# A gated cross-attention block on eight cores: more warm-up products on TensorE, and the position bias moved behind the values in the load queue

## The chip, the cores and the metric

The kernel runs on the 8 cores of one Trainium2 chip. Each core works on one of 8 batches by itself; all cores read the same weights from HBM and nothing is exchanged between them. The time is the device time of the slowest core in microseconds. The kernel before takes 150.16 us (median of 3 runs, 150.07 to 150.37).

## The reference

Per batch there are 128 tokens of width 512, a context of 128 rows of width 512, a byte mask, and two scalar gates. The block is a gated cross-attention with 32 heads of width 128 and a gated feed-forward part with eight small low-rank experts:

```
h   = rmsnorm(layernorm(x)) * ln_weight
q   = h @ w_q.T ; k = ctx @ w_k.T ; v = ctx @ w_v.T          # 32 heads of 128
s   = softmax(where(mask, q k^T + position_bias, -inf))      # one 128 x 128 bias a head
x1  = x + tanh(g_xattn) * (layernorm(x) + (s v) @ w_out.T)
y   = layernorm(x1)
out = x1 + tanh(g_ffn) * (y @ W_base.T + b_base + two experts chosen by a router, scaled by 2)
```

All of it is float32. The four attention weights of 8 MB each are read once by each core; the bias is 2 MB in all.

## The kernel before, in words

The five engines have programs written out by hand, tied by semaphores. The heads are taken in 8 groups of four. A group g has four weight blocks of 1 MB: KEY, QUERY, VALUE and OUTPUT. TensorE works in the order KEY g, transposed probabilities of g-1, QUERY g, attention of g-1, first half of VALUE g, scores g, second half of VALUE g, OUTPUT g-1; the last group has an order of its own, with `score_products(LAST)` ahead of its VALUE block. KEY and QUERY blocks are multiplied straight from `raw` (line 529, as float32, which TensorE runs as two passes, so the trace counts two matmuls for each product written in the code). VALUE and OUTPUT blocks are split first: ScalarE writes the upper part (line 306), VectorE the rest (line 388), and TensorE makes three passes (line 535). The first half of VALUE 0 alone is taken unsplit (line 550).

All loads are issued by SyncE on one queue, in the order of the list `BLOCKS`, into a ring of eight 1 MB slots (`raw`); the first three blocks are one DMA each (1024 KB), later ones two (512 KB). Ahead of a load that reuses a slot SyncE waits until the block that was there has been used (lines 204, 207 and 210). Position bias of a group, 256 KB, is issued by `load_bias` (lines 215 to 219) right after that group's KEY block, for group 0 after its QUERY block; from group 2 on it waits for the bias two groups back to have been used. GpSimd adds the mask to it (line 259, tile `bm`), and VectorE adds `bm` to the scores (line 407), after it has done the lower parts of VALUE g and OUTPUT g-1.

The start on TensorE (lines 605 to 613) is what the change touches:

```
            pe.wait_ge(zeros_ok, 1)
            keep_clock(WARM_UP, ps_o, zeros)
            pe.wait_ge(ident_ok, 1)
            pe.wait_ge(xs_ok, 1)
            for n in range(2):
                transposes(ps_xt[n], xs, xt_ps, PAIRS[n])
            pe.wait_ge(ctx_in, 16)
            stationary(KEY, 0)
            stationary(QUERY, 0)
```

`keep_clock` multiplies a tile by itself (zeros here) into a PSUM bank that nobody reads. `xs` is the normalised input, ready only after statistics on VectorE and GpSimd. `stationary(KEY, 0)` needs the context and the first weight block.

Of the kernel before, what the change touches and what calls it, by code (L numbers as in the profile page):

```python
# [25 lines left out]
EPS = 1e-5  # L26
SCALING = 32 / R
MASKED = 1e30
WARM_UP = 8


KEY, QUERY, VALUE, OUTPUT, BASE = range(5)
# [4 lines left out]
AT = {block: n for n, block in enumerate(BLOCKS)}  # L37
# [23 lines left out]
def split_count(n, piece):  # L61

    return sum((k, i) <= (n, piece) and (k, i) not in UNSPLIT for k in SPLIT for i in range(PIECES[k]))


def flamingo_block(nc, x, ctx_t, mask, small, bias, w_k, w_q, w_v, w_o, w_base, w_lora, w_up, b_base, out):
    weights = {KEY: w_k, QUERY: w_q, VALUE: w_v, OUTPUT: w_o}
    stack = ExitStack()
    with stack:
        def sb(name, shape, dt=F32):  # L70
            return stack.enter_context(nc.sbuf_tensor(name, shape, dt))

        def sem(name):
# [3 lines left out]
        zeros = sb("zeros", [P, P])  # L77
# [50 lines left out]
        ps_k, ps_q, ps_v, ps_s, ps_pt, ps_at, ps_o, ps_free = [  # L128
            stack.enter_context(nc.psum_tensor(f"bank{n}", [P, W], F32)) for n in range(8)]
# [38 lines left out]
        def cols(k):  # L168
            return slice(P * k, P * k + P)

        def chunks(n, piece, pieces=PIECES):
            size = DC // pieces[n]
            return slice(size * piece, size * piece + size)
# [21 lines left out]
        @block.sync  # L195
        def _(sp):
            def load(n, piece):
                kind, g = BLOCKS[n]
                own = chunks(n, piece, LOADS)
                before = n - RAW_RING  # L200
                if before >= 0 and piece == 0:
                    if before == AT[VALUE, 0]:

                        sp.wait_ge(block_used, before + 1)
                    elif before in SPLIT:

                        sp.wait_ge(lower_ok, split_count(before, PIECES[before] - 1))
                    else:

                        sp.wait_ge(block_used, before + 1)  # L210
                whole = w_base if kind == BASE else weights[kind][g]
                src = whole[:, W * own.start:W * own.stop].rearrange("p (c n) -> p c n", n=W)
                sp.dma_start(raw[:, n % RAW_RING, own, :], src).then_inc(raw_in[n % RAW_RING][piece], 16)  # L213

            def load_bias(g):
                if g >= 2:

                    sp.wait_ge(bm_ok, g - 1)
                sp.dma_start(bias_sb[:, g % 2, :, :], bias[g, :, :, :]).then_inc(bias_in[g % 2], 16)  # L219

            sp.dma_start(x_sb[:, :], x).then_inc(x_in, 16)
            sp.dma_start(ctx_raw[:, :, :], ctx_t).then_inc(ctx_in, 16)
            load(0, 0)
            sp.dma_start(small_sb[:, :], small).then_inc(small_in, 16)
            sp.dma_start(mask8[:, :], mask).then_inc(mask_in, 16)
            for n in range(1, len(BLOCKS)):
                for piece in range(LOADS[n]):
                    load(n, piece)
                kind, g = BLOCKS[n]
                if n == AT[QUERY, 0]:  # L230
                    load_bias(0)
                if kind == KEY:
                    load_bias(g)
                    if g == BB_WITH:
                        sp.dma_start(bb[:, :], b_base).then_inc(bb_in, 16)  # L235
            sp.dma_start(lora_w[:, :, :].rearrange("p c n -> p (c n)"), w_lora).then_inc(lora_in, 16)
            sp.dma_start(up_w[:, :], w_up).then_inc(up_in, 16)

            sp.wait_ge(y_ok, 1)
            sp.dma_start(out[:, HALVES[0]], y_sb[:, HALVES[0]]).then_inc(stored, 16)  # L240
            sp.wait_ge(stored, 16 * len(HALVES))
# [272 lines left out]
        def _(pe):  # L514
            def keep_clock(n, bank, tile):
                for _ in range(n):
                    pe.matmul(bank[:, 0:P], tile[:, :], tile[:, :], start=True, stop=True)

            def stationary(kind, g):

                n = AT[kind, g]
                dst, tokens = (ps_q, xt) if kind == QUERY else (ps_k, ctx_raw)
                for c in range(DC):
                    if c % (DC // PIECES[n]) == 0:
                        wait_loaded(pe, n, c * PIECES[n] // DC)
                    if (kind, g) == (QUERY, 0):
                        pe.wait_ge(xt_ok[c // 2], c % 2 + 1)
                    for h in range(GH):
                        mm = pe.matmul(dst[:, cols(h)], raw[:, n % RAW_RING, c, cols(h)], tokens[:, c, :],  # L529
                                       start=c == 0 and h == 0, stop=c == DC - 1 and h == GH - 1, skip_group_check=True)  # L530
                mm.then_inc(block_used, 1)
# [26 lines left out]
            def transposes(dst, src, done, part=(0, GH)):  # L558
                for k in range(*part):
                    last = pe.transpose(dst[:, cols(k)], src[:, cols(k)], ident[:, :])  # L560
                last.then_inc(done, 1)
# [43 lines left out]
# [3 lines that stand above are left out]
            pe.wait_ge(xs_ok, 1)  # L608
            for n in range(2):
                transposes(ps_xt[n], xs, xt_ps, PAIRS[n])  # L610
            pe.wait_ge(ctx_in, 16)
            stationary(KEY, 0)
            stationary(QUERY, 0)
# [113 lines left out]
```

## Time and profile before

| what | value |
|---|---|
| median of the runs | 150.16 us |
| the profiled execution, own time | 151.06 us |
| its slowest core (2), first to last instruction | 149.5 us |
| the quickest core (6) of it | 145.4 us |
| TensorE busy on core 2 | 136.8 us (92%) |
| VectorE, ScalarE, GpSimd busy | 74.3, 74.0, 16.8 us |
| HBM read by core 2 | 38.05 MB |

How to read it: times are in microseconds from the start of a core's span. A row of the timeline gives start, duration, engine, line, operation, the tile written and the tiles read, and how many instructions were merged; in brackets stands how long the engine was idle before and what ended that. "SPq" is SyncE's instruction stream, most of it the issuing of DMAs. A busy TensorE is not a TensorE at its peak.

### The profile page before, as it was taken

Reading aid. Unit: us, or ns where it says so; the run is one execution under the profiler, and the core shown is the slowest. Engines: PE = TensorE matmul, PEld = TensorE weight load, DVE = VectorE, ACT = ScalarE, POOL = GpSimd, SP = SyncE. Lnnn points to the kernel's source line nnn. Section 1 sums busy time; section 2 is a strip of 40 time slices with the busy share of each in tenths; the row PEclk is TensorE's granted clock in tenths of the full one; section 3 lists DMA queues with packets and bytes.
Section 4 is the critical chain, followed back from the end, with each engine's and each line's share of the span. In section 5 each row is a group of like instructions: output and inputs, shape, how many; then the busy total and the mean of one; then the engine's idle time right before and its main releaser. Section 6 shows DMA issues by size and latency. Waiting matters only on the chain.

```text
span 149.5 us, 2743 instructions; the slowest of 8 cores (145.4 to 149.5 us)
## 1 busy us (share of the span) xinstructions
PE 136.8 (92%) x941; PEld 124.1 (83%) x941; DVE 74.3 (50%) x108; ACT 74.0 (49%) x152; POOL 16.8 (11%) x36
## 2 busy tenths in 40 slices
PE   6369999999999999899999899999999996999792
PEld 6259979997999889888998699989998995877681
DVE  0331034187406744395336822772377237959872
ACT  0512145493529453673457256924782479765310
POOL 2312303000300053000300120003000200000100
PEclk9955999999999999999999999999999999999999
DMA  4999999999999999999999999999999997100002
GB/s 93 267 279 313 363 202 313 344 319 199 297 391 308 227 273 332 357 226 267 396 287 306 325 352 330 212 331 328 310 357 353 332 252 302 75 2 2 0 4 70
DMA packets 11534, 38.49 MB, mean 257 GB/s; under 512 B 1536, under 2 KB 1792, under 8 KB 11136
## 3 DMA queue, kind: packets, MB, share of 16 engines
q1 hardware_dynamic: 11376, 38.18, 82.5%
q8 instruction: 8, 0.13, 0.3%
q10 hardware_dynamic: 144, 0.13, 0.3%
q14 instruction: 6, 0.05, 0.1%
HBM read 38.05 MB, written 0.26 MB: 256 GB/s over the span
## 4 chain that ended last, share of the span: by engine, by line
SPq 37%; PE 36%; DMA 14%; issue 5%; DVE 3%; ACT 2%; DVEq 0%; ACTq 0%
SPq L213 33%; PE bank L535 14%; PE bank L529 14%; DMA raw<-in_w_o 14%; SPq L219 3%; PE bank L579 2%; PE bank L568 2%; PE bank L560 2%; DVE split L388 2%; ACT split L306 1%; SPq L235 1%; PE bank L651 1%; DVE y_sb L511 1%; DVE x L464 1%; PE bank L667 0%
## 5 line engine op out<-in xcount | busy, mean ns | idle before, releaser
L388 DVE TENSOR_TENSOR split<-raw,split 128x1024 fp32r<-128x1024 f32 (+1 forms) x34 | 40.4, 1193 | 46.0 <-ACT split L306 45.3
L306 ACT ACTIVATE split<-raw 128x1024 fp32r<-128x1024 f32 (+1 forms) x34 | 34.9, 1031 | 13.7 <-DMA raw<-in_w_v 9.0
L529 PEld LDWEIGHTS bank<-ctx_raw,raw 128*128 128x128 f32 x256 | 32.1, 205 | 1.9 <-issue 1.4
L529 PE MATMUL bank<-ctx_raw,raw 128*128 128x128 f32 x256 | 32.3, 289 | 1.0 <-DMA raw<-in_w_k 1.0
L529 PE MATMUL bank<-xt,raw 128*128 128x128 f32 x256 | 29.9, 275 | 0.0
L529 PEld LDWEIGHTS bank<-xt,raw 128*128 128x128 f32 x256 | 29.2, 192 | 0.0
L535 PE MATMUL bank<-split,ctx_hl 128*128 128x512 f32 x90 | 24.4, 408 | 0.6 <-DVE split L388 0.6
L323 ACT ACTIVATE p_sb<-p_sb,nmax 128x128 f32<-128x128 f32 x32 | 12.5, 391 | 20.1 <-DVE nmax L410 20.1
L535 PE MATMUL bank<-split,at_hl 128*128 128x512 f32 x84 | 21.3, 397 | 0.9 <-DVE split L388 0.9
L259 POOL TENSOR_TENSOR bm<-bias_sb,mneg 128x512 f32<-128x512 f32 x8 | 10.2, 1275 | 92.0 <-DMA bias_sb<-in_bias 92.0
L535 PEld LDWEIGHTS bank<-split,at_hl 128*128 128x128 f32 x84 | 15.4, 188 | 5.1 <-issue 2.0
L535 PEld LDWEIGHTS bank<-split,ctx_hl 128*128 128x128 f32 x90 | 15.9, 189 | 3.7 <-issue 0.8
L315 ACT ACTIVATE kt_sb<-bank 128x512 f32<-128x512 f32 x8 | 4.8, 597 | 16.2 <-PE bank L529 16.2
L568 PEld LDWEIGHTS bank<-kt_sb,qt_sb 128*128 128x128 f32 x64 | 8.3, 191 | 2.5 <-issue 2.0
L568 PE MATMUL bank<-kt_sb,qt_sb 128*128 128x128 f32 x64 | 8.5, 276 | 1.3 <-ACT qt_sb L315 1.3
L579 PE MATMUL bank<-pt_sb,v_sb 128*128 128x128 f32 x64 | 8.7, 277 | 0.3 <-ACT pt_sb L315 0.3
L579 PEld LDWEIGHTS bank<-pt_sb,v_sb 128*128 128x128 f32 x64 | 7.9, 192 | 0.7 <-issue 0.7
L420 DVE SCALAR_TENSOR_TENSOR p_sb<-p_sb,allowed,rinv 128x512 f32<-128x512 f32 (+1 forms) x9 | 7.6, 849 | 0.9
L417 DVE RECIPROCAL rinv<-sums 128x4 f32<-128x4 f32 (+1 forms) x9 | 1.6, 174 | 12.9 <-ACT p_sb L323 12.9
L315 ACT ACTIVATE qt_sb<-bank 128x512 f32<-128x512 f32 x8 | 4.7, 584 | 3.0 <-PE bank L529 3.0
L410 DVE TENSOR_REDUCE nmax<-p_sb 128x4 f32<-128x512 f32 (+1 forms) x9 | 5.6, 627 | 0.9
L399 DVE TENSOR_TENSOR at_hl<-bank,at_hl 128x512 fp32r<-128x512 f32 (+1 forms) x9 | 5.6, 627 | 0.8 <-ACT at_hl L315 0.8
(84 smaller groups left out, 90.5 us busy)
## 6 DMA issues: line engine op xcount, KB each, us to landing
raw<-in_w_o SPq DMA_DIRECT2D x16, 512.0 KB, 20.3
raw<-in_w_k SPq DMA_DIRECT2D x14, 512.0 KB, 20.2
raw<-in_w_q SPq DMA_DIRECT2D x14, 512.0 KB, 20.9
raw<-in_w_v SPq DMA_DIRECT2D x14, 512.0 KB, 20.0
bias_sb<-in_bias SPq DMA_DIRECT2D x8, 256.0 KB, 19.6
raw<-in_w_k SPq DMA_DIRECT2D x1, 1024.0 KB, 7.7
raw<-in_w_q SPq DMA_DIRECT2D x1, 1024.0 KB, 10.7
raw<-in_w_v SPq DMA_DIRECT2D x1, 1024.0 KB, 13.1
```

The source lines that it names most:

```text
L213: sp.dma_start(raw[:, n % RAW_RING, own, :], src).then_inc(raw_in[n % RAW_RING][piece], 16)
L259: pool.tensor_tensor(bm[:, g % 2, :, :], bias_sb[:, g % 2, :, :], spread, ALU.add).then_inc(bm_ok, 1)
L306: act.activation(part_of(n, piece, 0), raw_of(n, piece), ACT.Copy).then_inc(upper_ok, 1)
L315: act.activation(dst, src, ACT.Copy).then_inc(done, 1)
L323: last = act.activation(p_sb[:, cols(k)], p_sb[:, cols(k)], ACT.Exp, bias=nmax[:, k:k + 1], accum_out=sums[:, k:k + 1])
L388: ve.tensor_tensor(part_of(n, piece, 1), raw_of(n, piece), part_of(n, piece, 0).bitcast(F32), ALU.subtract).then_inc(lower_ok, 1)
L399: ve.tensor_tensor(at_hl[:, 1, own], ps_at_of[n][:, own], at_hl[:, 0, own].bitcast(F32), ALU.subtract).then_inc(at_lo_ok, 1)
L420: ve.scalar_tensor_tensor(own, own, allowed[:, 0:1], rinv[:, heads].unsqueeze(2).to_broadcast([P, part[1] - part[0], P]), ALU.mult, ALU.mu ...
L529: mm = pe.matmul(dst[:, cols(h)], raw[:, n % RAW_RING, c, cols(h)], tokens[:, c, :], start=c == 0 and h == 0, stop=c == DC - 1 and h == GH ...
L535: mm = pe.matmul(dst, left[a], right[b], start=first and n == 0, stop=last and n == 2, skip_group_check=True)
L568: last = pe.matmul(ps_s_of[n][:, cols(h)], qt_sb[:, cols(h)], kt_sb[:, cols(h)], start=True, stop=True)
L579: last = pe.matmul(ps_at_of[n][:, cols(h)], v_sb[:, cols(h)], pt_sb[:, cols(h)], start=True, stop=True)
```

## The change

The warm-up at the start grows from 8 to 12 products of `zeros`, five more are put behind the transposes of the input and ahead of the wait for the context, and the bias of every group is issued behind that group's VALUE block (the load of `b_base`, which goes with group 3's bias, moves along).

```diff
-WARM_UP = 8
+WARM_UP = 12
+KEEP_UP = 5
...
                 kind, g = BLOCKS[n]
-                if n == AT[QUERY, 0]:
-                    load_bias(0)
-                if kind == KEY:
+                if kind == VALUE:
                     load_bias(g)
                     if g == BB_WITH:
                         sp.dma_start(bb[:, :], b_base).then_inc(bb_in, 16)
...
             for n in range(2):
                 transposes(ps_xt[n], xs, xt_ps, PAIRS[n])
+
+            keep_clock(KEEP_UP, ps_o, zeros)
             pe.wait_ge(ctx_in, 16)
             stationary(KEY, 0)
```

## Rows read from the trace of the kernel before

**Rows 1.** Spans and mean granted TensorE clock of the cores.
```profile
core 2: 149.5 us, clock 0.977
...
core 4: 148.6 us, clock 1.000
...
core 6: 145.4 us, clock 0.975
```

**Rows 2.** The span of core 2 in 40 slices, DMA share in tenths.
```profile
DMA  4999999999999999999999999999999997100002
```

**Rows 3.** Timeline of core 2, the start on TensorE: start, duration, work, idle before.
```profile
1.48 3.49 PE L517 MATMUL bank<-zeros 128*128 128x128 f32 x16 [1.48 <-DVE zeros L423]
...
7.18 0.55 DVE L429 TENSOR_SCALAR xs<-x_sb,mv,scales 128x512 f32<-128x512 f32 x1 [1.65 <-POOL scales L273]
...
7.87 1.01 PE L560 MATMUL bank<-ident,xs 128*128 128x128 f32 x4 [2.90 <-DVE xs L429]
...
9.86 6.16 PE L529 MATMUL bank<-ctx_raw,raw 128*128 128x128 f32 x32 [0.98 <-DMA raw<-in_w_k]
...
15.86 3.74 PE L529 MATMUL bank<-xt,raw 128*128 128x128 f32 x32
```

**Rows 4.** Stretches of core 2: busy of PE, PEld, DVE, ACT, POOL; clock, DMA, GB/s.
```profile
10.00:11.00 1.00, 1.00 (x5) 1.00 (x6) 0.80 (x3) 0.72 (x3) 0.39 (x2) 0.50 1.04 296
...
16.00:17.00 1.00, 1.00 (x12) 1.00 (x11) 0.00 (x0) 0.60 (x1) 0.57 (x1) 1.00 0.99 410
```

**Rows 5.** Timeline of TensorE on core 1: the transposes.
```profile
7.41 0.63 PE L560 MATMUL bank<-ident,xs 128*128 128x128 f32 x4 [2.38 <-DVE xs L429]
```

**Rows 6.** Timeline of core 2, SyncE: the issues of QUERY 0 and VALUE 0.
```profile
3.40 0.44 SPq L213 DMA_DIRECT2D raw<-in_w_q  x1
...
4.93 0.62 SPq L213 DMA_DIRECT2D raw<-in_w_v  x1
```

**Rows 7.** DMA issues of core 2: count, size, us from issue to landing.
```profile
raw<-in_w_q SPq DMA_DIRECT2D x1, 1024.0 KB, 10.7
raw<-in_w_v SPq DMA_DIRECT2D x1, 1024.0 KB, 13.1
```

**Rows 8.** What SyncE's queue waited for longest on core 2: us, times, longest.
```profile
SPq L239 <- DVE y_sb L511: 29.1, 1, 29.1
```

**Rows 9.** Timeline of GpSimd on core 2: first row group 1's bias, last group 7's.
```profile
23.30 1.27 POOL L259 TENSOR_TENSOR bm<-bias_sb,mneg 128x512 f32<-128x512 f32 x1 [6.73 <-DMA bias_sb<-in_bias]
...
115.62 1.28 POOL L259 TENSOR_TENSOR bm<-bias_sb,mneg 128x512 f32<-128x512 f32 x1 [13.57 <-DMA bias_sb<-in_bias]
```

**Rows 10.** Timeline of TensorE on core 2: KEY 1, 6 and 7, and two waits.
```profile
23.44 3.73 PE L529 MATMUL bank<-ctx_raw,raw 128*128 128x128 f32 x32
...
63.64 1.64 PE L535 MATMUL bank<-split,ctx_hl 128*128 128x512 f32 x6 [0.65 <-DVE split L388]
...
83.18 2.98 PE L535 MATMUL bank<-split,at_hl 128*128 128x512 f32 x12 [0.72 <-DVE split L388]
...
100.91 3.73 PE L529 MATMUL bank<-ctx_raw,raw 128*128 128x128 f32 x32
...
115.81 3.73 PE L529 MATMUL bank<-ctx_raw,raw 128*128 128x128 f32 x32
```

**Rows 11.** Chain of core 2 in order of time: the piece ahead of 83.18.
```profile
59.50 21.02 DMA raw<-in_w_o
```

**Rows 12.** Timeline of core 2 in the last group, ScalarE, TensorE and VectorE.
```profile
124.07 1.06 ACT L306 ACTIVATE split<-raw 128x1024 fp32r<-128x1024 f32 x1 [0.29 <-DMA raw<-in_w_o]
...
125.76 1.13 PE L568 MATMUL bank<-kt_sb,qt_sb 128*128 128x128 f32 x8 [1.32 <-ACT qt_sb L315]
...
126.62 0.42 DVE L407 TENSOR_TENSOR p_sb<-bank,bm 128x256 f32<-128x256 f32 x1 [0.16 <-PE bank L568]
```

**Rows 13.** Timeline of TensorE on core 4: its last wait for a split.
```profile
83.62 2.98 PE L535 MATMUL bank<-split,at_hl 128*128 128x512 f32 x12 [0.64 <-DVE split L388]
```

**Rows 14.** Timeline of TensorE on core 2, after the attention: products like the warm-up's.
```profile
137.34 1.72 PE L517 MATMUL bank<-ident 128*128 128x128 f32 x14
```

## The prediction

> **What bounds the kernel now.** I read the spans of the cores first, then the page's slices, then the timeline of the start, and then asked who waits for whom along the slowest core.
>
> The cores end far apart, core 2 at 149.5 us and core 6 at 145.4 us [rows 1], though they do the same work; something that the cores don't share evenly sets the end. The slices show what: the DMA engines of core 2 are 90% busy or more from the second slice on until the 33rd, some 3.7 us a slice, so from 4 to about 123 us [rows 2]. SyncE never waits for TensorE in that time: the longest wait of its queue is for the output at the end [rows 8], and no wait for a free slot stands in the list below it. So the stream of loads runs at its own pace from start to end, and TensorE's progress can't hurry it.
>
> The pace of both can be read off. The bias of group 1 lands at 23.30 and that of group 7 at 115.62 [rows 9]; six groups in 92.32 us are 15.39 us a group. TensorE begins KEY 1 at 23.44 and KEY 7 at 115.81 [rows 10]: 92.37 us, or 15.40 a group. Where it is not held up it needs less, 115.81 - 100.91 = 14.90 us [rows 10]. So core 2's TensorE goes at the stream's pace. What holds it is seen in its rows: 0.65 us idle at 63.64 and 0.72 at 83.18, both for a split [rows 10], and behind the second one the chain has a DMA of OUTPUT weights that was 21.02 us under way [rows 11]: it landed at 80.52, was split, and TensorE went on at 83.18. In the last group ScalarE waits for the first half of OUTPUT 6 until 124.07, only then splits it and copies the queries, and TensorE stands idle for 1.32 us until 125.76 [rows 12]. From there to the end nothing but the rest of the work follows: 149.5 - 124.07 = 25.4 us behind a landing.
>
> **The change part by part.**
>
> *The start on TensorE.* Now 16 passes (8 products) run from 1.48 to 4.97, then TensorE is idle for 2.90 us until the input is normalised, does four transposes, is idle for 0.98 us until the keys' weights are there, and does KEY 0 in 6.16 us [rows 3] at a granted clock of 0.50, which is 1.2 GHz; QUERY 0, the same number of passes, runs at 1.00 (2.4 GHz) [rows 4] in 3.74 [rows 3]. What the engine did before the lower level was to stand idle twice. The change fills both gaps. Twelve products are 24 passes; at 3.49 / 16 = 0.218 us each [rows 3] they end at 1.48 + 5.23 = 6.7, ahead of the input (ready at 7.18 + 0.55 = 7.73 [rows 3]), and so cost nothing; the idle time left is about 1.2 us.
>
> The five products behind the transposes are ten passes. At the full clock the transposes take 0.63 us, as on core 1 [rows 5], and a pass 1.72 / 14 = 0.123 [rows 14]: 7.87 + 0.63 + 1.23 = 9.73, ahead of the weights at 9.86, so free. At the low clock it is 7.87 + 1.01 + 2.18 = 11.06, and KEY 0 starts 1.20 us late. I take the first, since the stretch that now precedes them is busy.
>
> KEY 0 at the full clock takes 3.73 us, as KEY 1 does [rows 10], instead of 6.16 [rows 3]; that is 2.43 us less, and it would end at 13.6. But QUERY 0's weights were issued at 3.40 [rows 6] and landed 10.7 us later [rows 7], at 14.1; so QUERY 0 starts at 14.1 instead of 15.86. The gain that TensorE takes out of the start is 1.76 us, not 2.43. Its bounds: at worst a loss of 1.20, at best 2.43 if the QUERY weights came sooner than on core 2. I take 1.76.
>
> *The bias.* It is 256 KB and the stream's order alone changes: QUERY g and VALUE g come 256 KB earlier, the bias 2 MB later, and OUTPUT g-1 and KEY g+1 stay where they were, byte for byte. VALUE 0 landed at 4.93 + 13.1 = 18.03 and QUERY 0 at 14.1 [rows 6, 7]; 1280 KB in 3.9 us make 256 KB worth 0.79 us. So VALUE 0 is there at 17.24, before QUERY 0 ends (14.1 + 3.7 = 17.8), and doesn't take the 1.76 us away. Later VALUE blocks come up to 0.79 us earlier: worth something only where a VALUE split is the last thing waited for.
>
> What the later bias could cost: it lands ahead of OUTPUT g-1, and VectorE adds it only after the lower parts of both halves of that block. In the last group, the tightest, OUTPUT 6's first half is on core 2 at 124.07 [rows 12]; half a block, 512 KB, takes some 1.6 us at the price above, so the bias is there at about 122.5, and GpSimd's sum 1.28 us later [rows 9], at 123.8. VectorE wants it at 126.62 [rows 12]: 2.8 us to spare. On SyncE, the wait in front of a bias now has the OUTPUT loads queued behind it instead of QUERY's; the sum it waits for belongs to the bias two groups back, on core 2 some 30 us earlier in the stream, while a block is issued some 20 us before it lands (21.02 [rows 11]); about 10 us to spare. I cost both at nothing. `b_base` is wanted only at the end.
>
> *The sum.* TensorE is 1.76 us ahead at VALUE 0 and meets the stream again within the next groups, which each take 14.90 us of its work and 15.39 of the stream's: the lead becomes longer waits at the same places. At 83.18 OUTPUT 4 still lands at 80.52, and OUTPUT 6 at 124.07, as the bytes ahead of them are the same. 149.5 + 0 - 0 = 149.5 for core 2. Core 4, next with 148.6 us [rows 1], ends no earlier either: its last wait is 0.64 us for an OUTPUT split at 83.62 [rows 13], and the bytes ahead of that one are the same too. Core 6, which has no wait for a split, gains, and isn't the slowest.
>
> The profiled execution took 151.06 us, 1.56 more than its span; the median of the runs is 0.90 lower. I predict 150.1 for the runs, its median less a few hundredths.
>
> **The rivals.**
>
> *A. TensorE bounds the runs that aren't profiled.* If the stream is quicker there, the start's gain reaches the end: 150.16 - 1.76 = 148.4. For it: the median is 0.90 under the profiled time. Against it: a core without late loads, core 6, ends at 145.4, which with 1.56 is 147.0; 150.16 is 3.2 us above that, nearly twice the 1.76 at stake, so the slowest core loses time to late loads there as well.
>
> The granted clock of core 2 is 0.977 in the mean [rows 1]; the Trainium skill ("TensorE: Matmul & The Clock Gate", section "Terms") prices throttled time at its length times the share of the clock that is withheld. By that rule 0.023 x 149.5 = 3.4 us would come back, an estimate from its formula, and 150.16 would go to 146.7; the rows disagree from 14.1 us on, where a landing and not the clock sets the start of QUERY 0, and I give that full price 2 in 100, inside A's chance.
>
> *B. A part comes through.* If on the slowest core the last late load is a VALUE block, that block comes 0.79 us sooner and the end with it, down to 149.4. For it: VALUE is waited for on core 2 at 63.64 [rows 10]. Against it: an OUTPUT wait follows at 83.18, and one is the last on core 4 too [rows 10, 13].
>
> *C. Slower: the clock falls again in mid-kernel.* TensorE now runs into the stream with 1.76 us in hand, and that lead turns into idle time at the first VALUE and OUTPUT splits, in the group that KEY 1 opens at 23.44 [rows 10]. If it is one lump on top of a wait already there, it nears the 2.90 us that stood before the low clock at the start [rows 3]. The price is that of a KEY block at half clock, 2.43 us, giving 152.6; it decides once a single wait is longer than some 2 us. Against it: the waits of 0.65 to 1.32 us [rows 10, 12] cost no clock (KEY 6 and 7 take 3.73), and there are four places per group to spread the lead over.
>
> *D. Slower by little*: the bias is late in some group after all, or the low clock remains and KEY 0 starts 1.20 us late on a core that doesn't catch up: 150.5 to 151.
>
> *E. The change doesn't do what it says*: the clock is still low in KEY 0. The stream hides that too: 150.2.
>
> **How the numbers follow.** No change (the forecast with E) 0.58, B 0.18, A 0.12, C 0.05, D 0.07. A difference under 0.2% (0.3 us) is one that a measurement can't tell from none. Faster is A and B, 0.30; slower is C and D, 0.12. The likeliest case by itself is 149.9 to 150.4. To hold the time 8 times in 10 the range takes in B, the upper part of A and most of D: 148.4 to 150.8.
>
> **What would show it.** In the changed kernel's profile KEY 0 should take 3.7 us, QUERY 0 start at about 14, and the granted clock stay at 1.00; TensorE's waits for splits should be 1 to 2 us longer in all on the slow cores, the first of them before 40 us; in the last group ScalarE's wait for OUTPUT 6 and TensorE's for the queries should be there again, on more cores than before; the landing of OUTPUT 6 on the slowest core at about 124. If the slowest core has no wait for a load behind 60 us, or OUTPUT 6 lands more than 0.5 us sooner, the argument is wrong; if a KEY or QUERY block in mid-kernel takes 6 us, C was right.

## The result, and the profile after

The changed kernel takes 165.02 us in the median (164.91 to 165.37), the one before 150.12 beside it: a ratio of 1.1031 [1.098, 1.1083]; the profiled execution took 165.09. It is 10% slower; "no change" was wrong, and so was the range. Comparisons leave out executions in which one die ran slower than the other, and what happens here can look like that; so each experiment below is read by a count as well, of how many pairs of cores fell in all of its executions.

The spans of the cores with their mean granted TensorE clock, changed kernel (compare [rows 1]):

```profile
core 0: 163.2 us, clock 0.830
core 1: 163.5 us, clock 0.827
core 2: 147.2 us, clock 0.997
core 3: 147.4 us, clock 0.988
core 4: 163.2 us, clock 0.829
core 5: 162.6 us, clock 0.828
core 6: 147.4 us, clock 1.000
core 7: 148.7 us, clock 1.000
```

There are two kinds of core, and the low ones come in pairs: 0 with 1, 4 with 5. The four at about 1.00 end at 147.2 to 148.7 us, where the cores of before ended; the four at 0.83 end 15 us later. The page of the slowest core, 1 (busy times, the clock and the DMA share in 40 slices, the chain by engine; compare [rows 2]):

```profile
PE 155.6 (95%) x959; PEld 144.3 (88%) x959; DVE 75.0 (46%) x108; ACT 72.9 (45%) x152; POOL 17.8 (11%) x36
...
PEclk9999888888888888888888888888888888888887
DMA  4899999999999999999999998899888100000001
...
PE 87%; DMA 5%; DVE 2%; issue 2%; ACT 1%; SPq 0%; DVEq 0%; ACTq 0%
```

The clock has a 9 for four slices and an 8 from there to the last but one. The DMA engines are done by slice 31, at about 127 us, and TensorE works on alone for 36 us: it is the bound now. When the clock falls is seen in stretches of half a microsecond (busy time of PE, PEld, DVE, ACT, POOL; granted clock; DMA share; GB/s), first core 0, with a stretch near the end, then core 1 (compare [rows 4]):

```profile
14.50:15.00 0.50, 0.50 (x7) 0.50 (x6) 0.00 (x0) 0.00 (x0) 0.00 (x0) 1.00 1.19 303
15.00:15.50 0.50, 0.50 (x6) 0.50 (x6) 0.00 (x0) 0.00 (x0) 0.00 (x0) 0.84 1.03 229
15.50:16.00 0.50, 0.50 (x6) 0.50 (x6) 0.00 (x0) 0.00 (x0) 0.00 (x0) 0.81 0.75 209
...
130.00:135.00 5.00, 5.00 (x40) 5.00 (x39) 0.54 (x1) 2.72 (x4) 0.00 (x0) 0.81 0.01 3
...
14.50:15.00 0.50, 0.50 (x7) 0.50 (x6) 0.00 (x0) 0.49 (x1) 0.00 (x0) 1.00 1.14 377
15.00:15.50 0.50, 0.50 (x6) 0.50 (x5) 0.00 (x0) 0.00 (x0) 0.00 (x0) 0.91 0.80 262
15.50:16.00 0.50, 0.50 (x6) 0.50 (x5) 0.00 (x0) 0.00 (x0) 0.00 (x0) 0.81 1.11 320
```

Both cores go from 1.00 to 0.81 just after 15.0 us, in the middle of QUERY 0, with TensorE busy throughout; 0.81 of 2.4 GHz is 1.95 GHz, neither of the two levels that the kernel before went through. And it stays: 0.81 still stands at 130 us. TensorE's timeline on core 0 shows what that costs (start, duration, operation, idle before; compare [rows 3, 10]):

```profile
1.47 5.36 PE L516 MATMUL bank<-zeros 128*128 128x128 f32 x24 [1.47 <-DVE zeros L422]
7.33 0.63 PE L559 MATMUL bank<-ident,xs 128*128 128x128 f32 x4 [0.50 <-DVE xs L428]
7.79 1.28 PE L516 MATMUL bank<-zeros 128*128 128x128 f32 x10
9.88 3.81 PE L528 MATMUL bank<-ctx_raw,raw 128*128 128x128 f32 x32 [0.81 <-DMA raw<-in_w_k]
13.75 4.28 PE L528 MATMUL bank<-xt,raw 128*128 128x128 f32 x32
22.61 4.43 PE L528 MATMUL bank<-ctx_raw,raw 128*128 128x128 f32 x32
...
110.24 4.45 PE L528 MATMUL bank<-ctx_raw,raw 128*128 128x128 f32 x32
...
127.75 4.44 PE L528 MATMUL bank<-ctx_raw,raw 128*128 128x128 f32 x32
```

KEY 0 runs at the full clock as was wanted, 3.81 us. QUERY 0 already takes 4.28, and each later KEY 4.4 instead of 3.73. A group takes 127.75 - 110.24 = 17.51 us, where before TensorE needed 14.90 and the stream 15.39 [rows 9, 10]. The 13.7 us between core 0 here and core 2 before (163.2 - 149.5) are made up so: KEY 1 starts 0.83 earlier; the six groups to KEY 7 take 105.14 instead of 92.37, 12.77 more; the work behind KEY 7 35.45 instead of 33.69, 1.76 more. 12.77 + 1.76 - 0.83 = 13.70.

Core 0's SyncE now waits for free slots, which did not occur before [rows 8] (us in all, times, longest):

```profile
SPq L211 <- PE bank L528: 30.6, 8, 6.2
```

The order has turned round: the stream waits for TensorE.

Core 2, whose pair stayed at 1.00, is where the steps of the prediction can be read (TensorE's timeline):

```profile
10.04 3.81 PE L528 MATMUL bank<-ctx_raw,raw 128*128 128x128 f32 x32 [0.51 <-DMA raw<-in_w_k]
13.79 3.81 PE L528 MATMUL bank<-xt,raw 128*128 128x128 f32 x32
21.45 3.73 PE L528 MATMUL bank<-ctx_raw,raw 128*128 128x128 f32 x32
...
36.57 1.62 PE L534 MATMUL bank<-split,at_hl 128*128 128x512 f32 x6 [1.32 <-DVE split L387]
...
114.82 3.73 PE L528 MATMUL bank<-ctx_raw,raw 128*128 128x128 f32 x32
```

KEY 1 comes 1.99 us sooner than before and KEY 7 0.99 sooner [rows 10]; a wait of 1.32 us for a split has come in at 36.57.

### The profile page after: what moved, and what is told of

It reads as the page before. It is cut to its first block, busy times and chain, and to the rows that moved or that the text cites. A ratio compares the mean times of both kernels' runs of the same rounds, so it can differ in the third digit from the quotient of the medians.

```text
span 163.5 us, 2779 instructions; the slowest of 8 cores (147.2 to 163.5 us)
## 1 busy us (share of the span) xinstructions
PE 155.6 (95%) x959; PEld 144.3 (88%) x959; DVE 75.0 (46%) x108; ACT 72.9 (45%) x152; POOL 17.8 (11%) x36
## 4 chain that ended last, share of the span: by engine, by line
PE 87%; DMA 5%; DVE 2%; issue 2%; ACT 1%; SPq 0%; DVEq 0%; ACTq 0%
PE bank L528 41%; PE bank L534 29%; PE bank L567 5%; DMA raw<-in_w_k 5%; PE bank L578 5%; PE bank L559 3%; PE bank L549 1%; DVE split L387 1%; PE bank L652 1%; DVE y_sb L510 1%; ACT split L305 1%; PE bank L668 0%; DVE x L463 0%; PE bank L516 0%; DVE x1c L467 0%
## 5 line engine op out<-in xcount | busy, mean ns | idle before, releaser
L528 PEld LDWEIGHTS bank<-ctx_raw,raw 128*128 128x128 f32 x256 | 34.8, 219 | 2.2 <-issue 1.6
L528 PE MATMUL bank<-ctx_raw,raw 128*128 128x128 f32 x256 | 34.9, 304 | 1.4 <-DMA raw<-in_w_k 1.4
L528 PE MATMUL bank<-xt,raw 128*128 128x128 f32 x256 | 35.4, 306 | 0.0
L528 PEld LDWEIGHTS bank<-xt,raw 128*128 128x128 f32 x256 | 34.7, 222 | 0.0
L534 PE MATMUL bank<-split,ctx_hl 128*128 128x512 f32 x90 | 27.4, 449 | 0.0
L534 PE MATMUL bank<-split,at_hl 128*128 128x512 f32 x84 | 23.8, 436 | 0.0
L534 PEld LDWEIGHTS bank<-split,at_hl 128*128 128x128 f32 x84 | 18.2, 219 | 3.5
L534 PEld LDWEIGHTS bank<-split,ctx_hl 128*128 128x128 f32 x90 | 18.5, 220 | 2.7
L516 PE MATMUL bank<-zeros 128*128 128x128 f32 x34 | 5.9, 346 | 1.5 <-DVE zeros L422 1.5
L314 ACT ACTIVATE at_hl<-bank 128x512 fp32r<-128x512 f32 (+1 forms) x9 | 5.0, 550 | 4.7 <-PE bank L578 4.7
```

Of the source, the lines that this page charges most:

```text
L314: act.activation(dst, src, ACT.Copy).then_inc(done, 1)
L534: mm = pe.matmul(dst, left[a], right[b], start=first and n == 0, stop=last and n == 2, skip_group_check=True)
```

## The experiments

"Fallen" means here that the mean granted clock of both cores of a pair is below 0.84 in an execution, which a clock of 0.81 from the start gives. The kernel before, run beside these experiments, shows 2 fallen pairs out of 312 (78 executions), and 13 that came out between 0.85 and 0.94; when those lost the clock isn't on record. The changed kernel shows 9 of 16 in its first runs.

**Which part of the change.** e1_products has the products alone (the bias stays):

```diff
-WARM_UP = 8
+WARM_UP = 12
+KEEP_UP = 5
...
+            keep_clock(KEEP_UP, ps_o, zeros)
             pe.wait_ge(ctx_in, 16)
             stationary(KEY, 0)
```

> The seventeen products without the moved bias. Theory 1 (the onset: the granted clock drops to 0.81 where both cores of a pair go into KEY 0, the first dense work on real data, at the full clock): 164 to 166 us, two or three pairs at a mean clock of 0.83 and spans of 163, as in the changed kernel. Theory 2 (the moved bias brings the lower clock, through a changed overlap of loads and engines): 149.5 to 150.5, no core under 0.97.

166.19 us, a ratio of 1.0937 [1.0845, 1.1029]; 18 of 20 pairs fallen. The products by themselves make a change of that size.

e2_bias has the moved bias alone (eight products, none behind the transposes):

```diff
-                if n == AT[QUERY, 0]:
-                    load_bias(0)
-                if kind == KEY:
+                if kind == VALUE:
                     load_bias(g)
```

> The moved bias alone, with 8 warm-up products and none behind the transposes. Theory 1: no pair at 0.83, KEY 0 at half clock on most cores, and the time within 0.3 us of the kernel before, as the stream of loads sets the end: 149.9 to 150.4. Theory 2: 164 to 166.

153.43 us in the median, with the kernel before at 152.13. One of 16 pairs fell, in an execution of 167.87 us; the other three took 151.28 to 153.57. So the bias is not the cause of the 10%; whether it costs a little stayed open for e9_bias_again.

e8_changed_again is the changed kernel once more, on another chip:

> The changed kernel itself on another chip, beside the kernels that follow. Theory 1a: 9 of 16 pairs were at the lower clock in its first four executions; with products alone it was 34 of 40 on another chip. If the moved bias spares pairs, its share stays clearly under that; if not, it is the same here: three or four pairs in each execution, 164 to 167 us.

165.85 us against 152.37, 12 of 16 pairs. The result isn't one chip's.

**Which of the products.** e3_warm12: only `WARM_UP = 12`.

> Twelve warm-up products, none behind the transposes, bias where it was before. TensorE is idle for 1 us ahead of the transposes and for 1 to 2 us ahead of KEY 0. Theory 1: the time follows the clock in KEY 0. Where most cores still enter KEY 0 at the full clock (3.8 us for its 32 passes) pairs fall to 0.81 and it takes 163 to 166; where it is at half clock (6 us), 150. Theory 3 (the number of products ahead of the real work, whatever the clock in KEY 0): in between, with fewer pairs at 0.81 than in the first kernel of this call.

151.94 against 152.13, 0.9996 [0.9951, 1.0042]; 0 of 40 pairs. KEY 0 takes 5.2 to 6.45 us on seven cores of the profiled execution: twelve alone don't keep the clock up.

e4_keep5: eight products ahead as before, five behind the transposes (`KEEP_UP = 5` alone).

> Eight warm-up products and five behind the transposes, bias as before. TensorE is idle for 2 to 3 us ahead of the transposes. Theory 1: most cores lose the clock at 8 us as in the kernel before, but the five products and the transposes make dense work from 7.5 us on, so it is back sooner, at 11 to 12 us inside KEY 0; with real data at half clock for only 1 to 2 us ahead of the full clock, a part of the pairs may fall: 150 or 163 to 166 by run. Theory 3: thirteen products against eight, a lower share of pairs than with seventeen.

166.03 us in the median, but from 153.84 to 166.69: 6 of 24 pairs fell, one in each of five of the six executions. In the execution without any, KEY 0 took 3.9 to 5.1 us, so on most cores it began at the low clock. Between them the two halves suggest a pattern: the surer KEY 0 has the full clock, the more pairs fall.

e1_again repeats the products alone, for the clock's course on more cores:

> The seventeen products again, as the measure for the other kernels of this call. Every theory: most pairs fall to 0.81 inside QUERY 0, some 5 us after KEY 0 began, and it takes 164 to 167 us.

166.16 us, 16 of 20 pairs. One pair was spared in the profiled execution (spans and clocks):

```profile
core 2: 163.9 us, clock 0.827
core 3: 164.1 us, clock 0.829
core 4: 148.3 us, clock 1.000
core 5: 148.8 us, clock 0.986
```

KEY 0 of this pair, core 4 and then core 5, on TensorE's timeline:

```profile
10.05 3.81 PE L530 MATMUL bank<-ctx_raw,raw 128*128 128x128 f32 x32 [0.81 <-DMA raw<-in_w_k]
...
11.24 5.44 PE L530 MATMUL bank<-ctx_raw,raw 128*128 128x128 f32 x32 [2.30 <-DMA raw<-in_w_k]
```

Core 5 got its weights late, idled for 2.30 us, and ran most of KEY 0 at half clock; both cores of the pair kept 1.00 from there on. Counted over the eight profiled executions in which zeros go ahead of an unbroken KEY 0 (the changed kernel twice, e1 twice, e3, e4, e7 and e12): where KEY 0 took at most 3.85 us on both cores, 17 of 20 pairs fell; where one core needed longer, 1 of 12. (One of the three that were spared all the same is cores 6 and 7 of the changed kernel above.)

**Data or activity.** Zeros and real data keep the clock up alike; if they don't spare the pairs alike, more than KEY 0's clock is at work. e6_real_ramp multiplies the context by itself, five times once it has landed and five behind the transposes; e7_late_zeros has the same ten products at the same places with `zeros` for `ctx_raw[:, 0, :]`.

```diff
-WARM_UP = 8
+WARM_UP = 5
+KEEP_UP = 5
...
-            keep_clock(WARM_UP, ps_o, zeros)
+            pe.wait_ge(ctx_in, 16)
+            keep_clock(WARM_UP, ps_o, ctx_raw[:, 0, :])
...
-            pe.wait_ge(ctx_in, 16)
+            keep_clock(KEEP_UP, ps_o, ctx_raw[:, 0, :])
             stationary(KEY, 0)
```

> Ten products around the transposes, five ahead and five behind as soon as the context has landed (5 us), and all of them on the context's real data instead of zeros. They begin at the half clock. Theory 1a: the real data at the half clock are the intermediate step, few pairs fall although KEY 0 goes mostly at the full clock: 151 to 153. Theory 1b: pairs fall as often as KEY 0 begins at the full clock on both cores: 164 to 167 in most runs if KEY 0 takes under 4.5 us.

> The same ten products at the same places, on zeros. It differs from the kernel just before it in this list by the data alone. Theory 1a: pairs fall more often than with real data, in most runs: 164 to 167. Theory 1b: as often as with real data, since the clock over time is the same.

e6: 153.06 us, 1.004 [0.9982, 1.0098], 1 of 40 pairs fallen, 4 more with a clock of 0.88 to 0.89: four of its ten executions took 161.69 to 165.73. e7: 166.27 us, 1.0952 [1.0855, 1.1049], 22 of 24. TensorE on e6's core 0:

```profile
7.88 1.28 PE L518 MATMUL bank<-ctx_raw 128*128 128x128 f32 x10
10.71 3.81 PE L530 MATMUL bank<-ctx_raw,raw 128*128 128x128 f32 x32 [1.54 <-DMA raw<-in_w_k]
14.50 3.81 PE L530 MATMUL bank<-xt,raw 128*128 128x128 f32 x32
```

and on e7's core 1:

```profile
8.37 1.84 PE L518 MATMUL bank<-zeros 128*128 128x128 f32 x10
10.21 3.81 PE L530 MATMUL bank<-ctx_raw,raw 128*128 128x128 f32 x32
13.86 4.29 PE L530 MATMUL bank<-xt,raw 128*128 128x128 f32 x32
```

KEY 0 is equally fast on these two cores, and only the one that comes from zeros falls, in QUERY 0. In e6's profile two of the four pairs had KEY 0 in 3.81 us on both cores, and neither fell. So the data of the products ahead make the difference, and the full clock in KEY 0 isn't enough for a fall. e14_real_last keeps the twelve products of zeros and has real data only in the five behind the transposes (`keep_clock(KEEP_UP, ps_o, ctx_raw[:, 0, :])` behind the wait for the context):

> Twelve products of zeros, and the five behind the transposes taken from the context instead of zeros. Theory S, that the last data ahead of KEY 0 matter: ramp of real data directly ahead, few pairs fall, about 152.5 to 153. Theory I, that dense real data at the full clock behind a stretch of zeros is what counts, wherever KEY 0 begins: the dense stretch only begins 1.2 us earlier, most pairs fall, about 166.

7 of 52 pairs fell, and 2 more came out at 0.89; the ratio is 1.0027 [0.9965, 1.0089]. Nearer to theory S; 7 of 52 against e6's 1 of 40 is too few to rank the two.

**What in KEY 0 counts.** e5_woven puts a product of zeros behind each real one of KEY 0 but the last, e10_woven_fifth behind every fourth, four in all; both keep the twelve and the five:

```diff
                     for h in range(GH):
                         mm = pe.matmul(dst[:, cols(h)], raw[:, n % RAW_RING, c, cols(h)], tokens[:, c, :],
...
+                        if (kind, g) == (KEY, 0) and h == 1:
+                            keep_clock(1, ps_o, zeros)
```

> As the first kernel, but in KEY 0 a product of zeros stands behind each product on real data, so that KEY 0 goes at the full clock with half its work on zeros and lasts some 7.2 us instead of 3.8. Theory 1a (what counts is a sudden step from idle or zeros to dense real data at the full clock): the step is halved, few pairs or none fall, 151 to 153 with KEY 0 at the full clock. Theory 1b (what counts is that both cores of a pair have the full clock from the start of KEY 0, whatever the data): most pairs fall, 164 to 167.

> Zeros woven into KEY 0 more thinly: one product of zeros behind every four on real data (four in all instead of fifteen), everything at the full clock. Theory 1a: the step at the onset is four fifths of the full one, so the share of fallen pairs lies between none (half the work on zeros) and 34 in 40 (none of it): some pairs in some executions. If any weaving spares every pair, what counts is not the size of the step but an interruption.

No pair fell, of 44 and of 40 (one of e10's came out at 0.862): 152.28 us, 1.0025 [0.9986, 1.0063], and 152.53, 1.0029 [0.9985, 1.0073]. KEY 0 was at the full clock on both cores of three of e5's four profiled pairs and of two of e10's, so a slow KEY 0 is not what spared those. e12_nine_zeros has the four extra products too, but ahead of KEY 0 (`KEEP_UP = 9`); e13_lump has them in one lump in the middle of KEY 0 (`if (kind, g, c, h) == (KEY, 0, 1, GH - 1): keep_clock(4, ps_o, zeros)`).

> Nine products of zeros behind the transposes instead of five, nothing inside KEY 0: the same four extra products as in the weaving of every fifth product, but all ahead of KEY 0. If what spared the pairs there was only the later end of the start (four products, 0.5 us), pairs stay at 1.00 here too and the time is about 152.5. If it is what runs inside KEY 0, most pairs (over half) fall to 0.81 and the time is about 166.

> Twelve and five products of zeros, and four more in one lump in the middle of KEY 0. Theory S (the step itself: dense real products right behind zeros at the full clock): the step is there twice, at KEY 0's start and behind the lump; pairs fall, about 166, over half of them. Theory I (the load summed over the first microseconds of KEY 0 and QUERY 0): the sum is the same as with every fifth product woven, so hardly a pair falls, about 152.5.

e12: 165.73 us, 11 of 32 pairs fallen, at least one in every execution: four products more ahead of KEY 0 (0.9 us, and not the 0.5 expected) don't spare them alone, though fewer fall than in e1. e13: 153.14, 1.0043 [0.9998, 1.0089], 1 of 48, and 3 more at 0.89 to 0.93. The lump on core 0:

```profile
10.81 2.02 PE L530 MATMUL bank<-ctx_raw,raw 128*128 128x128 f32 x16 [1.37 <-DMA raw<-in_w_k]
12.67 1.06 PE L518 MATMUL bank<-zeros 128*128 128x128 f32 x8
13.56 1.95 PE L530 MATMUL bank<-ctx_raw,raw 128*128 128x128 f32 x16
15.35 3.74 PE L530 MATMUL bank<-xt,raw 128*128 128x128 f32 x32
```

The step from zeros to dense real data stands there twice and hardly a pair falls, so the step alone isn't enough: theory S in its plain form is out. The load summed over KEY 0 and QUERY 0 (theory I) is out too, as e6 has the same two blocks at the same speed as e1, behind more real products, and is mostly spared. What goes with most of the falls is both together, products of zeros first and then KEY 0 and QUERY 0 unbroken at the full clock on two cores. That is a description and not a rule: 3 of the 20 such pairs counted above were spared, and e14, with real products last, has 7 falls. What the chip compares stays open.

**The bias by itself.** e9_bias_again is e2_bias on another chip, e11_real_bias is e6 with the moved bias.

> The moved bias alone with more executions: whether it does anything by itself. Theory 1a with the stream of loads as the bound: the ratio to the kernel before lies within 0.4% of 1 and hardly any pair falls at the onset. Rival: the first look (153.4 against 152.1) was no chance, and the bias behind the values costs 0.5% or more.

> The ten products on the context's real data together with the moved bias: the change's aim, KEY 0 at the full clock, without most of the falls. If the start of TensorE were worth its 1.76 us, 150.3 against 152.1 on such a chip; if the stream of loads is the bound, as the fast executions of the same products without the moved bias say, the same as the kernel before within 0.4%, with a fallen pair in some executions.

e9: 153.9 us, 1.0105 [1.0035, 1.0175], no pair fallen of 24. e11: 153.49, 1.0056 [1.0006, 1.0106], beside e6's 1.004, with 1 of 48 fallen. By itself the moved bias cost about 1% here; on top of e6's products no cost can be told. On the slowest core of e9's profile, core 2, the last group is late by its weights (ScalarE and TensorE; compare [rows 12]):

```profile
127.40 1.06 ACT L304 ACTIVATE split<-raw 128x1024 fp32r<-128x1024 f32 x1 [1.92 <-DMA raw<-in_w_o]
...
129.09 1.13 PE L566 MATMUL bank<-kt_sb,qt_sb 128*128 128x128 f32 x8 [2.28 <-ACT qt_sb L313]
```

OUTPUT 6 is there 3.33 us later than on core 2 before, in a stream of the same bytes; VectorE never waited for the bias on that core. The 3.33 us aren't all the bias's: the kernel before itself takes 152.37 us on this chip, 2.2 more than where its trace was taken. Why the stream lands later isn't settled: another execution with the same order (e2's) has core 2 at 147.4 us.

No version beat the kernel before.

## Why the prediction was wrong

**What held.** On core 2 the warm-up ended at 1.47 + 5.33 = 6.80 (6.7 was said), the transposes took 0.63 and the ten passes 1.28, done before the weights; KEY 0 took 3.81 (3.73) and QUERY 0 started at 13.79 (14.1). Core 3 showed the other bound of that step: transposes at 1.09, the ten passes in 2.34, KEY 0 at 11.04. The added lead did turn into a wait for a split before 40 us. And "the stream eats the gain" is shown by two kernels whose clock stays up: in e6 QUERY 0 starts at 14.2 to 14.8 us on the eight cores of the profile (before 15.2 to 16.8), in e5, whose woven products take time themselves, at 17.0 to 18.1. A start 1 to 2 us sooner gives 1.004 and one that much later 1.0025, both intervals holding 1; rival A's 148.4 / 150.16 = 0.988 lies outside. On e6's slowest core, 4, TensorE's waits for splits are (us, times, longest)

```profile
PE bank L536 <- DVE split L389: 3.6, 4, 1.4
```

where core 2 before waited 1.5 us in all, three times, 0.65 and 0.72 of it at the two places shown [rows 10]. (The block that landed at 80.52 there is OUTPUT 3 and not OUTPUT 4, as 83.18 falls between KEY 4 at 70.14 and KEY 5 at 86.01; the argument doesn't hang on it.)

**What failed** is the step "KEY 0 at the full clock takes 3.73 us, as KEY 1 does", with its silent second half, that all behind it stays as it was; "the granted clock stay at 1.00" was the sign named for it, and it didn't come on the four slow cores. The 3.73 us were read off blocks that follow a KEY 0 at half clock [rows 3, 10], and moved to a place where they follow zeros. There the clock goes to 0.81 on most pairs, and the whole rest is paid for: 12.77 us in the groups and 1.76 behind them. With that the second step fails too, that the stream sets the end: on core 1, the slowest, TensorE waits for no load or split behind KEY 0, which the prediction had named as a sign against itself. The start was also read a little wrong: the engine stood idle once before the lower level, and not twice, as core 2 before is at 0.50 from 8.0 us on, ahead of its second wait. The slow KEY 0 of the kernel before looked like a loss of 2.43 us; it hid in the stream anyway, and by the count under e1_again it goes with being spared.

**The rivals.** C let the clock fall, but by another mechanism: a long wait, half clock, one block, 152.6 us. The fall came with no wait ahead of it, to 0.81, and for good. So C's place, price and condition were all off, and 0.12 for "slower" was too little. The forecast that TensorE can't matter because the stream bounds had a margin in it that should have been written down: 15.39 of the stream against 14.90 of TensorE [rows 9, 10] is 3%, and anything that makes TensorE 3% slower turns the bound round.

The rival that was missing can be named: the Trainium skill ("TensorE: Matmul & The Clock Gate", section "Seeing it yourself") describes a limiter of peak current that takes a whole die to 13/16 of the clock, 1.95 GHz, once three cores of the die run dense products, holds it there while the load lasts, and isn't set off by zeros. The value, the holding and the data's part agree with the traces here (0.81; from 15.5 us to the end; e6 against e7). Two things don't: the fall goes by pairs, as in the 105 fallen pairs no core fell without its partner while in 37 cases just one pair of a die fell; and the kernel before has all eight cores in dense products at 1.00, with 2 pairs of 312 fallen. That the limiter is what acted here is thus likely from the value, and not shown.

**The bias**, priced at nothing, came out at 1.0105 [1.0035, 1.0175] by itself, some 1.6 us; in e11, beside e6's products, no such cost can be told. The margins worked out for it did hold (on core 2 of the changed kernel GpSimd has the last group's sum ready at 119.59 + 1.30 = 120.89 and VectorE takes it at 124.26, 3.4 us to spare where 2.8 was said):

```profile
119.59 1.30 POOL L258 TENSOR_TENSOR bm<-bias_sb,mneg 128x512 f32<-128x512 f32 x1 [11.36 <-DMA bias_sb<-in_bias]
...
124.26 0.43 DVE L406 TENSOR_TENSOR p_sb<-bank,bm 128x256 f32<-128x256 f32 x1
```

What the step took for granted, that the same bytes land at the same time in another order, is what e9's time puts in doubt.

## What to carry to other kernels

Price a clock gained at the start together with what it may cost behind it: look at the granted clock of the next stretches on every core, and work out how much slower TensorE may become before it is the bound (here 3%). If zeros keep the clock up ahead of dense work on all cores, try real data, or a few products of zeros inside the first block, before concluding anything from the time; and if the gain hides behind a stream of loads anyway, leave the slow block where it is.

## What the runs showed of the hardware

- A granted clock of 0.81 beside 0.50 and 1.00. It came some 5 us after KEY 0 began (core 0: 9.88, and just after 15.0), within the same half microsecond or the next on both cores of a pair, and held to the end.
- It goes by pairs of cores (0 and 1, 2 and 3, 4 and 5, 6 and 7): 105 fallen pairs, never one core by itself.
- The data of products whose result nobody uses made 9% of the kernel's time: ten products of the context 153.06 us, the same ten of zeros 166.27 (medians; four of the ten executions with the context took 161.69 to 165.73).
- Four products of zeros inside KEY 0, about 0.9 us of TensorE, brought the fallen pairs from 34 of 40 (e1, twice) to 0 of 40 (spread) and 1 of 48 (in one lump); the same four ahead of KEY 0, to 11 of 32.
- At 0.81 a group took 17.51 us instead of 14.90, 1.18 times as long, and a KEY block 4.44 instead of 3.73, 1.19 times, while 1/0.81 is 1.23: part of the time doesn't go by this clock. Which part wasn't tried.
- The granted clock of a trace isn't low wherever the products are slow: on core 0 of the kernel before it reads 1.00 from 10 to 13 us, where 5 to 7 passes of KEY 0 run in a microsecond, and 1.00 from 14 us on, where 12 do. In the first microseconds the passes' own time is the surer sign.
